# An attention layer on eight cores: x in four lots, three lots' statistics ahead of their normalisation, the unit matrix made on GpSimd

## The chip, the cores and the metric

The kernel runs on the eight cores of one Trainium2 chip. Each core has five engines that run their own instruction lists and wait for each other by semaphores: TensorE (PE, matrix products and transposes into PSUM), VectorE (DVE), ScalarE (ACT), GpSimd (POOL) and SyncE (SP), which here only issues DMAs. ScalarE issues DMAs too. The metric is device time in microseconds (us) of the slowest core; an execution counts as long as its last core takes.

## What is computed

A batch of 2 sequences of 1024 rows with 128 features goes through a layer normalisation without weights, and then through causal attention with 16 heads of 8 features and, beside it, a dense product with weights and inputs rounded to fp8. The result is x + attention + dense.

```python
xn = (x - mean(x)) / sqrt(var(x) + 1e-5)
Q, K, V = heads(xn @ WQ), heads(xn @ WK), heads(xn @ WV)     # 16 heads of 8
score = Q @ K.T / sqrt(8) + causal_mask
score = exp(score - max(score)); score /= sum(score)
att = merge_heads(score @ V) @ WO
y = fp8(xn / s_in) @ fp8(kernel / s_k) * (s_in * s_k)        # bf16 around it
out = x + att + (y + bias)
```

## The kernel before

**Sharing.** Four cores share one sequence. Each takes 256 of its 1024 query rows (every fourth row, `xq`: 2 tiles of 128) and needs all 1024 rows as keys and values (`xk`: 8 tiles, in two halves of 4). So a core normalises ten tiles of x: tiles 0 and 1 are the queries, 2 to 5 K's first half, 6 to 9 K's second half. `CHUNKS` holds these three pieces.

**The front of the program.** SyncE loads xq, the constants (`consts`: unit matrix and head selector) and K's second half; ScalarE loads K's first half, the weights and the masks (`bits`). VectorE takes the statistics (`bn_stats`, `bn_aggr`, L528 and L534) of tiles 0 to 5 in one lot, ScalarE the square roots (`take_std`, L428), VectorE the reciprocals (L540) and five of the six normalised tiles (`normalise_tile`, L290); GpSimd normalises tile 5. TensorE transposes every tile with the unit matrix (`turn_x`, L676), ScalarE copies the transposed tiles to SBUF (`take_xnT`, L433), TensorE multiplies by WQ or WK (`project`, L686 to L690), and ScalarE copies the product to `qk` (`take_qk`, L439 and L441). K's first half is projected in two halves of 256 columns, and VectorE copies the second of them (L563). K's second half follows later, between the first maximum matmuls.

**Three parts.** Queries and keys are split into three bf16 numbers whose sum is the fp32 value. ScalarE rounds the first part (`cut_part(0, n)`, L451), GpSimd subtracts it (`take_rest`, L389), ScalarE rounds the rest (`cut_part(1, n)`), and GpSimd subtracts again (`take_low`, L393). Here n is 0 for the queries, 1 and 2 for the halves of K. Each part is then spread by DMAs into rows of `qt` (queries, six transfers of 64 KB, L299) and `kr` (keys, six transfers of 128 KB for each half, L305), so that one bf16 matmul adds up all products of parts. SyncE issues, in this order: three transfers of the queries' first part, three of the first half's first part, two of its second part, one of the queries' third part, one of the first half's third part; then three of the second half. ScalarE issues two of the queries and four of the second half.

**The maximum and the rest.** The 16 heads run in four groups. For each group ten units `A` compute scores for the row maximum on TensorE (`max_scores`, L751, mask L759), and VectorE reduces them (L584, L580). Group 0 does this in fp32 straight from `qk`, before the spread parts have arrived; groups 1 to 3 use `kr` and `qt`, so the first unit of group 1 waits for all six key transfers of the first half and all query transfers. After that come the scores with the maximum subtracted (L817), the exponential on ScalarE (L496) and the values (L838), woven together in the order that the string `ORDER` writes out by hand.

**What sets the order.** Every engine's list is written by hand; nothing is reordered. An instruction that waits holds everything behind it on its engine, DMA issues on SyncE and ScalarE included.

Of the kernel before, what the change touches and what calls it, by code (L numbers as in the profile page):

```python
# [18 lines left out]
fp32 = mybir.dt.float32  # L19
# [74 lines left out]
CONSTS = {}  # L94
_at = 0
for _name, _width in (("eye", 128), ("heads", J // 2)):
    CONSTS[_name] = slice(_at, _at + _width)
    _at += _width
NCONST = _at

# [53 lines left out]
def layer_kernel(nc, xk, xq, w_in, wf, s_in, s_k, bias, consts_in, bits_in, out):  # L154
    ctx = ExitStack()
    with ctx:
# [7 lines left out]
        consts = sb("consts", [128, NCONST], fp32)  # L164
        bits = sb("bits", [128, 3 * 64], u32)
# [52 lines left out]
        TURN_BANKS = [0, 1, 2]  # L218
        Q_BANK, K_BANKS, K_HALF_BANK, V_BANKS = 3, [0, 1], 6, [7, 3]
        ps_y, ps_attT = ps[:, 0:QT, 0:D], ps[:, QT:2 * QT, 0:128]  # L220

        x_loaded = [sem(f"x_loaded{n}") for n in range(len(CHUNKS))]
        consts_loaded = sem("consts_loaded")
        w_loaded = [sem(f"w_loaded{n}") for n in range(2)]
# [19 lines left out]
        half_projected = sem("half_projected")  # L244
# [3 lines left out]
        qk_half_ready = sem("qk_half_ready")  # L248
# [31 lines left out]
        def const(name):  # L280
            return consts[:, CONSTS[name]]

        def proj(n):
            return ps[:, ([Q_BANK] + K_BANKS)[n], 0:CHUNKS[n][1] * 128]

        strip_eye, mask, ident = (bits[:, 64 * n:64 * (n + 1)].bitcast(bf16) for n in range(3))
        vr_heads = vr[:, :, 0:H * VC].rearrange("p t (h e) -> p t h e", h=H)
# [4 lines left out]
        def load_x(eng, n, src):  # L292
            first, tiles = CHUNKS[n]
            eng.dma_start(xs[:, first:first + tiles, :], src).then_inc(x_loaded[n], 16)
# [50 lines left out]
        def _(pool):  # L345


            pool.memset(kr[:].rearrange("p n a t -> p (n a t)").bitcast(fp32), BF16_ONES).then_inc(rows_set, 1)  # L348
# [3 lines left out]
            pool.wait_ge(rstd_ready, 1)  # L352
# [43 lines left out]
            take_rest(0)  # L396
            take_rest(1)
            take_low(0)
# [16 lines left out]
        def _(act):  # L415
            load_x(act, 1, xk[0])
            for n in range(2):
                act.dma_start(w_sb[:, 2 * n:2 * n + 2, :], w_in[:, 2 * n:2 * n + 2, :]).then_inc(w_loaded[n], 16)
            act.dma_start(bits[:], bits_in).then_inc(bits_loaded, 16)
# [5 lines left out]
            def take_std(n):  # L425
                tiles = slice(LOTS[n].start, LOTS[n].stop)
# [3 lines left out]
            def take_xnT(n):  # L430
                first, tiles = CHUNKS[n]
                act.wait_ge(turned, n + 1)
                act.activation(xnT[:, first * 128:(first + tiles) * 128], ps[:, TURN_BANKS[n], 0:tiles * 128], ACT.Copy  # L433
                               ).then_inc(xnT_ready, 1)

            def take_qk(n):
                act.wait_ge(projected, n + 1)
                if n == 1:
                    act.activation(qk[:, CUTS[1]][:, 0:C // 2], proj(1)[:, 0:C // 2], ACT.Copy).then_inc(qk_ready, 1)  # L439
                else:  # L440
                    act.activation(qk[:, CUTS[n]], proj(n), ACT.Copy).then_inc(qk_ready, 1)  # L441

            def cut_part(p, n):

                if p == 0:
                    act.wait_ge(qk_ready, n + 1)
                    if n == 1:
                        act.wait_ge(qk_half_ready, 1)
# [9 lines left out]
            take_std(0)  # L458
# [489 lines left out]
```

## Time and profile before

| | us |
|---|---|
| median of 3 runs (lowest, highest) | 61.08 (60.88, 61.17) |
| profiled execution | 61.01 |
| its span on core 2, the slowest core | 59.5 |
| spans of the eight cores | 58.6 to 59.5 |
| busy on core 2: TensorE, VectorE, ScalarE, GpSimd | 51.1, 38.4, 32.6, 28.6 |

The span runs from a core's first to its last instruction; 1.5 us of the profiled execution lie around it. Busy time alone doesn't tell what ends last: TensorE is busy for 86% of the span, but much of that is in stages in which it is handed its work by others. All rows below are of core 2 unless another core is named; each core's own timeline starts at its own zero.

### The profile page before, as it was taken

What the parts mean: (1) busy time and instruction counts of PE and PEld (TensorE: products, weight loads), DVE (VectorE), ACT (ScalarE), POOL (GpSimd) and SP (SyncE); (2) the same over time, 40 slices, a digit from 0 to 9 for tenths busy, and PEclk for the clock granted to TensorE, in tenths of its full rate; (3) what the DMA queues carried; (4) which work ended last, traced back from release to release, by engine and by line L of the source; (5) the groups of instructions that cost most, each with busy time, mean ns of one, the idle gap of its engine ahead of it and who ended that gap; (6) DMA issues with size and microseconds to landing.
All of it is one profiled execution on the core that took longest, in us unless ns stands there. A gap on an engine that the chain in (4) does not pass through costs nothing.

```text
span 59.5 us, 2454 instructions; the slowest of 8 cores (58.6 to 59.5 us)
## 1 busy us (share of the span) xinstructions
PE 51.1 (86%) x896; PEld 26.1 (44%) x896; DVE 38.4 (65%) x119; ACT 32.6 (55%) x50; POOL 28.6 (48%) x43
## 2 busy tenths in 40 slices
PE   0999888599998998989999899999979999993720
PEld 0333155232133766736455463465436555551410
DVE  1609595858929668799999499993955712612230
ACT  0090228646170943559944589486969469962300
POOL 4999130465707487778786888887000040000000
PEclk9999999999999999999999999999999999999985
DMA  0298632047572997000000000000000000000003
GB/s 0 52 288 101 213 63 52 4 98 185 140 203 61 248 256 154 0 11 0 0 11 0 6 0 11 0 0 11 0 0 11 0 0 6 11 0 0 0 0 88
DMA packets 4459, 3.40 MB, mean 57 GB/s; under 512 B 992, under 2 KB 4192, under 8 KB 4448
## 3 DMA queue, kind: packets, MB, share of 16 engines
q1 hardware_dynamic: 3008, 1.97, 13.5%
q10 hardware_dynamic: 1440, 1.28, 9.8%
q8 instruction: 7, 0.11, 0.9%
q14 instruction: 4, 0.03, 0.3%
HBM read 1.15 MB, written 0.13 MB: 22 GB/s over the span
## 4 chain that ended last, share of the span: by engine, by line
PE 53%; SPq 13%; DMA 11%; DVE 6%; issue 6%; ACT 5%; DVEq 0%; ACTq 0%
PE ps L838 17%; PE ps L817 11%; PE ps L751 10%; SPq L305 6%; SPq L299 6%; DMA kr<-parts 6%; DMA xs<-xq 5%; PE ps L759 2%; DVE stats L528 2%; DVE xn L290 2%; PE ps L697 2%; PE ps L771 2%; PE ps L795 2%; PE ps L826 2%; PE ps L881 1%
## 5 line engine op out<-in xcount | busy, mean ns | idle before, releaser
L584 DVE TENSOR_REDUCE half_max<-ps 128x1 f32<-128x512 f32 (+1 forms) x32 | 19.7, 651 | 4.8 <-PE ps L759 3.2
L496 ACT ACTIVATE probs<-ps 128x1024 f32<-128x1024 f32 (+1 forms) x20 | 18.2, 938 | 5.9 <-PE ps L826 5.8
L838 PE MATMUL ps<-probs,vr 128*32 128x256 f32 (+7 forms) x256 | 11.4, 293 | 0.1
L751 PE MATMUL ps<-kr,qt 64*32 64x512 bf16 (+3 forms) x144 | 8.0, 330 | 0.4 <-DMA kr<-parts 0.4
L751 PE MATMUL ps<-qk,q_first 64*32 64x512 f32 (+3 forms) x96 | 7.5, 490 | 0.9 <-DVE qk L563 0.7
L817 PE MATMUL ps<-qz,kr 64*128 64x256 bf16 (+7 forms) x128 | 7.4, 225 | 0.5 <-ACT qz L507 0.5
L666 PE MATMUL ps<-idle 128*128 128x512 bf16 x14 | 5.6, 581 | 1.6 <-DVE idle L517 1.6
L759 PE MATMUL ps<-bits 64*32 64x128 bf16 (+1 forms) x96 | 5.8, 234 | 0.3 <-issue 0.3
L838 PEld LDWEIGHTS ps<-probs,vr 128*32 128x32 f32 x256 | 4.8, 109 | 2.8 <-issue 1.4
L389 POOL TENSOR_TENSOR rest<-qk,parts 128x512 f32<-128x512 f32 (+1 forms) x3 | 3.0, 999 | 5.4 <-ACT parts L451 5.4
L817 PEld LDWEIGHTS ps<-qz,kr 64*128 64x128 bf16 x128 | 3.2, 94 | 5.2 <-issue 5.0
L580 DVE TENSOR_REDUCE half_max<-ps 128x2 f32<-128x256 f32 (+1 forms) x8 | 4.4, 555 | 1.2 <-PE ps L759 1.0
L751 PEld LDWEIGHTS ps<-kr,qt 64*32 64x32 bf16 x144 | 2.9, 89 | 3.9 <-issue 2.2
L826 PE MATMUL ps<-bits 64*128 64x128 bf16 (+1 forms) x40 | 4.2, 205 | 0.0
L751 PEld LDWEIGHTS ps<-qk,q_first 64*32 64x32 f32 x96 | 2.2, 105 | 4.2 <-issue 4.0
L666 PEld LDWEIGHTS ps<-idle 128*128 128x128 bf16 x14 | 1.9, 138 | 4.8 <-issue 4.8
L393 POOL TENSOR_TENSOR parts<-rest,parts 128x512 bf16<-128x512 f32 (+1 forms) x3 | 3.0, 994 | 1.9 <-ACT parts L451 1.9
L348 POOL MEMSET kr<- 128x4096 f32 x1 | 3.5, 3511 | 0.4 <-POOLq L885 0.4
L411 POOL TENSOR_TENSOR dense_bias<-dense,bias_sb 128x256 bf16<-128x256 bf16 x1 | 0.7, 667 | 5.9 <-DVE dense L635 5.9
L433 ACT ACTIVATE xnT<-ps 128x512 f32<-128x512 f32 (+1 forms) x3 | 1.6, 526 | 3.5 <-PE ps L676 3.5
L528 DVE BATCH_NORM_STATS2 stats<-xs 128x6 f32<-128x128 f32 x10 | 2.1, 276 | 1.8 <-DMA xs<-xq 1.8
L759 PEld LDWEIGHTS ps<-bits 64*32 64x32 bf16 x96 | 2.6, 92 | 1.3 <-issue 1.2
(89 smaller groups left out, 72.0 us busy)
## 6 DMA issues: line engine op xcount, KB each, us to landing
kr<-parts SPq DMA_DIRECT2D x8, 128.0 KB, 3.3
kr<-parts ACTq DMA_DIRECT2D x4, 128.0 KB, 3.3
xs<-xk ACTq DMA_DIRECT2D x1, 256.0 KB, 3.4
w_sb<-w_in ACTq DMA_DIRECT2D x2, 128.0 KB, 6.0
xs<-xk SPq DMA_DIRECT2D x1, 256.0 KB, 6.1
qt<-parts SPq DMA_DIRECT2D x4, 64.0 KB, 2.0
xs<-xq SPq DMA_DIRECT2D x1, 128.0 KB, 3.2
qt<-parts ACTq DMA_DIRECT2D x2, 64.0 KB, 3.1
```

What stands on the lines that cost most here:

```text
L299: eng.dma_start(qt[i:128:8, :, :].rearrange("p a t -> p (a t)"), parts[:, p, 0:SQ]).then_inc(q_loaded, 16)
L305: eng.dma_start(kr[i:128:8, n, :, :].rearrange("p a t -> p (a t)"), parts[:, p, CUTS[n + 1]]).then_inc(k_loaded[n], 16)
L348: pool.memset(kr[:].rearrange("p n a t -> p (n a t)").bitcast(fp32), BF16_ONES).then_inc(rows_set, 1)
L496: act.activation(probs[:, n % P_RING, :].rearrange("p (n c) -> p n c", n=J)[:, :, 0:used], ps_scores[:, n % S_RING, :, :].rearrange("p b ( ...
L580: return dve.tensor_reduce(flat[:, ends[0]:ends[1] + 1:ends[1] - ends[0]], bank[:, 0:2 * 128 * pieces[0][3]].rearrange("p (u k) -> p u k", ...
L584: last = dve.tensor_reduce(flat[:, at:at + 1], bank[:, col:col + 128 * tiles], AX.X, ALU.max, negate=True)
L666: pe.matmul(ps[:, 7, :], idle[:, 0:128], idle[:], start=True, stop=True)
L751: last = pe.matmul(bank[STRIP * n:STRIP * (n + 1), col:col + tiles * 128], queries, keys, start=(m == 0), stop=not masked and m == len(pie ...
L759: last = pe.matmul(diagonals if apart > 128 else diagonals.rearrange("p (u c) -> p u c", u=count), strip_eye[rows, 0:STRIP], mask[rows, :] ...
L817: pe.matmul(banks[:, h, at:at + width(t)], tile_keys(2 * g + a, t)[rows], qz[rows, 2 * g + a, STRIP * t:SQ], start=(at == 0), stop=False, ...
L826: last = pe.matmul(diagonals, mask[rows, :], strip_eye[rows, 0:2 * pieces * STRIP].rearrange("p (a u c) -> p a u c", a=2, u=pieces), start ...
L838: last = pe.matmul(ps_out[32 * j:32 * j + 32, STRIP * t:SQ], vr[:, t, VC * (J * g + j):VC * (J * g + j) + VW], probs[:, n % P_RING, at:at ...
```

## The change

x is loaded and normalised in four lots instead of three loads and two lots: the queries, two lots of two tiles for K's first half, and K's second half. K's first half is loaded by ScalarE (its first two tiles) and SyncE (the other two). VectorE takes statistics and aggregates of three lots before the first reciprocal; then it normalises the three lots. Each lot has its own transposed copy, projection and copy to `qk`, all on ScalarE; VectorE's copy of half the keys is gone. The unit matrix is no longer loaded: GpSimd makes it at its start (a memset and an `affine_select`), ahead of its other memsets. The head selector is part of `bits`, which SyncE now loads behind x. The weights come in three transfers instead of two. GpSimd normalises tile 3 instead of tile 5, subtracts the queries twice before it goes on to the keys, and waits for VectorE's nine normalised tiles ahead of that. TensorE runs 13 instead of 14 idle products at the start and three of 256 columns behind the projections.

```diff
-WARM = 14
+WARM = 13
+LOTS = [(0, QT), (QT, 2), (QT + 2, 2), (QT + KT // 2, KT // 2)]
 CHUNKS = [(0, QT), (QT, KT // 2), (QT + KT // 2, KT // 2)]
-LOTS = [range(0, QT + KT // 2), range(QT + KT // 2, NT)]
-POOL_TILES = [QT + 3]
+LOTS_OF = [1, 3, 4]
+POOL_TILES = [QT + 1]
...
         def _(sp):
             load_x(sp, 0, xq)
-            sp.dma_start(consts[:], consts_in).then_inc(consts_loaded, 16)
-            load_x(sp, 2, xk[1])
+            load_x(sp, 2, xk[0][:, 2:4, :])
+            load_x(sp, 3, xk[1])
+            sp.dma_start(bits[:], bits_in).then_inc(bits_loaded, 16)
...
         def _(pool):
+            pool.memset(eye[:], 1.0).then_inc(eye_set, 1)
+            pool.wait_ge(eye_set, 1)
+            pool.affine_select(out=eye[:], in_=eye[:], pattern=[[-1, 128]], compare_op=ALU.is_equal, fill=0.0, base=0,
+                               channel_multiplier=1).then_inc(eye_set, 1)
...
-            pool.wait_ge(rstd_ready, 1)
+            pool.wait_ge(rstd_ready, 2)
             normalise_tile(pool, POOL_TILES[0]).then_inc(xn_ready_pool, 1)
...
             take_rest(0)
+            take_low(0)
+            pool.wait_ge(xn_ready, NT - len(POOL_TILES))
             take_rest(1)
-            take_low(0)
             take_low(1)
...
         def _(act):
-            load_x(act, 1, xk[0])
-            for n in range(2):
-                act.dma_start(w_sb[:, 2 * n:2 * n + 2, :], w_in[:, 2 * n:2 * n + 2, :]).then_inc(w_loaded[n], 16)
-            act.dma_start(bits[:], bits_in).then_inc(bits_loaded, 16)
+            load_x(act, 1, xk[0][:, 0:2, :])
+            act.dma_start(w_sb[:, 0:1, :], w_in[:, 0:1, :]).then_inc(w_loaded[0], 16)
+            act.dma_start(w_sb[:, 1:2, :], w_in[:, 1:2, :]).then_inc(w_loaded[1], 16)
+            act.dma_start(w_sb[:, 2:4, :], w_in[:, 2:4, :]).then_inc(w_loaded[2], 16)
...
         def _(pe):
+            def keep_warm(count):
+                for _ in range(count):
+                    pe.matmul(ps[:, A_BANK + A_RING - 1, 0:C // 2], idle[:, 0:128], idle[:, 0:C // 2], start=True, stop=True)
...
-            pe.wait_ge(consts_loaded, 16)
+            pe.wait_ge(eye_set, 2)
             turn_x(0)
             turn_x(1)
             project(0)
+            turn_x(2)
             project(1)
+            project(2)
+            keep_warm(3)
             pe.wait_ge(bits_loaded, 16)
```

Two lists show what moved. The first is VectorE's, from its first statistic to the head selection of the queries (`q_first`). Before:

```order
L528 BN_STATS stats<-xs 128x6 x6
L534 BN_AGGR moments<-stats 128x2 x6
L540 RECIPROCAL rstd<-std 128x6
L290 TENSOR_SCALAR xn<-xs,moments,rstd 128x128 x5
L528 BN_STATS stats<-xs 128x6 x4
L534 BN_AGGR moments<-stats 128x2 x4
L559 TENSOR_SCALAR q_first<-qk,consts 128x256 x2
```

And now, up to the same place:

```order
L519 BN_STATS stats<-xs 128x6 x2
L525 BN_AGGR moments<-stats 128x2 x2
L519 BN_STATS stats<-xs 128x6 x2
L525 BN_AGGR moments<-stats 128x2 x2
L519 BN_STATS stats<-xs 128x6 x2
L525 BN_AGGR moments<-stats 128x2 x2
L531 RECIPROCAL rstd<-std 128x2 x2
L281 TENSOR_SCALAR xn<-xs,moments,rstd 128x128 x3
L531 RECIPROCAL rstd<-std 128x2
L281 TENSOR_SCALAR xn<-xs,moments,rstd 128x128 x2
L519 BN_STATS stats<-xs 128x6 x4
L525 BN_AGGR moments<-stats 128x2 x4
```

The six statistics of the first three lots come in three pairs, and all of them still stand ahead of the first normalisation.

The second is ScalarE's, from its first square root to its first query transfers (`qt<-parts`). Here `parts<-qk 128x256` is the rounding of the queries' first part, for which SyncE's first transfer waits. Before:

```order
L428 ACTIVATE std<-moments,eps 128x6
L433 ACTIVATE xnT<-ps 128x256
L433 ACTIVATE xnT<-ps 128x512
L441 ACTIVATE qk<-ps 128x256
L428 ACTIVATE std<-moments,eps 128x4
L451 ACTIVATE parts<-qk 128x256
L439 ACTIVATE qk<-ps 128x256
L451 ACTIVATE parts<-qk 128x512
L451 ACTIVATE parts<-rest 128x256
L299 DMA qt<-parts 16x8x256 x2
```

Now:

```order
L425 ACTIVATE std<-moments,eps 128x2 x3
L429 ACTIVATE xnT<-ps 128x256 x2
L433 ACTIVATE qk<-ps 128x256
L429 ACTIVATE xnT<-ps 128x256
L433 ACTIVATE qk<-ps 128x256
L425 ACTIVATE std<-moments,eps 128x4
L433 ACTIVATE qk<-ps 128x256
L441 ACTIVATE parts<-qk 128x256
L441 ACTIVATE parts<-qk 128x512
L441 ACTIVATE parts<-rest 128x256
L290 DMA qt<-parts 16x8x256 x2
```

The queries' rounding stood behind the copy of their projection and one square root; it now stands behind the copies of both lots of K's first half as well.

## Rows read from the trace of the kernel before

**Rows 1.** Page, part 4: shares of the chain that ended last, by engine

```profile
PE 53%; SPq 13%; DMA 11%; DVE 6%; issue 6%; ACT 5%; DVEq 0%; ACTq 0%
```

**Rows 2.** Chain in order of time: start us, us, what

```profile
1.07 3.21 DMA xs<-xq
...
10.71 0.62 SPq L299
...
14.19 1.31 SPq L305
...
16.90 1.78 SPq L299
...
18.77 3.54 DMA kr<-parts
```

**Rows 3.** TensorE's timeline: start us, us, instruction xcount [idle before <-releaser]

```profile
8.97 0.67 PE L690 MATMUL ps<-xnT,w_sb 128*128 128x256 f32 x2
...
11.66 1.41 PE L751 MATMUL ps<-qk,q_first 64*32 64x512 f32 x16 [0.68 <-DVE qk L563]
...
21.02 1.16 PE L697 MATMUL ps<-w_sb,xnT 128*128 128x128 f32 x8
22.55 0.74 PE L751 MATMUL ps<-kr,qt 64*32 64x512 bf16 x12 [0.37 <-DMA kr<-parts]
```

**Rows 4.** TensorE's timeline on core 6 (first two) and core 5 (last two)

```profile
21.93 0.61 PE L751 MATMUL ps<-kr,qt 64*32 64x512 bf16 x12
...
25.29 0.39 PE L817 MATMUL ps<-qz,kr 64*128 64x256 bf16 x4
...
22.34 0.69 PE L751 MATMUL ps<-kr,qt 64*32 64x512 bf16 x12 [0.29 <-DMA kr<-parts]
...
25.55 0.39 PE L817 MATMUL ps<-qz,kr 64*128 64x256 bf16 x4 [0.21 <-ACT qz L507]
```

**Rows 5.** VectorE's timeline, statistics to normalisation

```profile
4.38 1.26 DVE L528 BATCH_NORM_STATS2 stats<-xs 128x6 f32<-128x128 f32 x6 [1.76 <-DMA xs<-xq]
5.74 0.51 DVE L534 BATCH_NORM_AGGREGATE moments<-stats 128x2 f32<-128x6 f32 x6
6.75 0.19 DVE L540 RECIPROCAL rstd<-std 128x6 f32<-128x6 f32 x1 [0.49 <-ACT std L428]
7.05 1.42 DVE L290 TENSOR_SCALAR xn<-xs,moments,rstd 128x128 f32<-128x128 f32 x5
```

**Rows 6.** DMA issues: queue and count, KB each, us from issue to landing

```profile
xs<-xk ACTq DMA_DIRECT2D x1, 256.0 KB, 3.4
...
xs<-xq SPq DMA_DIRECT2D x1, 128.0 KB, 3.2
...
bits<-bits_in ACTq DMA_DIRECT2D x1, 96.0 KB, 7.4
consts<-consts_in SPq DMA_DIRECT2D x1, 65.0 KB, 5.2
```

**Rows 7.** Quarter microseconds: busy us per engine (instructions), TensorE clock, DMA share, GB/s

```profile
3.50:3.75 0.25, 0.25 (x2) 0.05 (x1) 0.00 (x0) 0.25 (x1) 0.25 (x1) 1.00 0.99 349
...
4.50:4.75 0.25, 0.25 (x2) 0.15 (x1) 0.25 (x2) 0.03 (x1) 0.25 (x2) 1.00 0.20 6
4.75:5.00 0.25, 0.25 (x3) 0.02 (x1) 0.25 (x3) 0.00 (x0) 0.25 (x1) 1.00 0.21 10
```

**Rows 8.** GpSimd's timeline

```profile
1.06 3.51 POOL L348 MEMSET kr<- 128x4096 f32 x1 [0.39 <-POOLq L885]
...
5.60 0.33 POOL L351 MEMSET vr<- 128x128 f32 x1
7.14 0.84 POOL L290 TENSOR_SCALAR xn<-xs,moments,rstd 128x128 f32<-128x128 f32 x1 [1.22 <-DVE rstd L540]
...
12.38 1.17 POOL L389 TENSOR_TENSOR rest<-qk,parts 128x512 f32<-128x512 f32 x1 [0.93 <-ACT parts L451]
...
15.22 1.15 POOL L393 TENSOR_TENSOR parts<-rest,parts 128x512 bf16<-128x512 f32 x1 [1.04 <-ACT parts L451]
```

**Rows 9.** ScalarE's timeline (ACTq: its DMA issues)

```profile
2.49 0.45 ACTq L419 DMA_DIRECT2D bits<-bits_in  x1
...
9.74 0.39 ACT L441 ACTIVATE qk<-ps 128x256 f32<-128x256 f32 x1
...
10.22 0.42 ACT L451 ACTIVATE parts<-qk 128x256 bf16<-128x256 f32 x1
```

**Rows 10.** SyncE's issues on core 2 (first row) and on core 1

```profile
1.53 0.42 SPq L321 DMA_DIRECT2D consts<-consts_in  x1
...
11.39 1.87 SPq L299 DMA_DIRECT2D qt<-parts  x3
...
19.13 3.42 SPq L305 DMA_DIRECT2D kr<-parts  x3
```

More of the change, by code:

```diff
@@ L161, in sem @@
             return ctx.enter_context(nc.semaphore(name))
-        consts = sb("consts", [128, NCONST], fp32)
-        bits = sb("bits", [128, 3 * 64], u32)
+        eye = sb("eye", [128, 128], fp32)
+        bits = sb("bits", [128, 3 * 64 + J // 2], u32)
         idle = sb("idle", [128, C], bf16)
@@ L216, in layer_kernel @@
         ps_out = ps[:, 7, 0:SQ]
[L218 to L219 removed]
+        TURN_BANKS, PROJ_BANKS, V_BANKS = [0, 1, 2, 0], [3, 7, 1, 2], [7, 3]
         ps_y, ps_attT = ps[:, 0:QT, 0:D], ps[:, QT:2 * QT, 0:128]
[L222 to L224 removed]
+        x_loaded = [sem(f"x_loaded{n}") for n in range(len(LOTS))]
+        eye_set = sem("eye_set")
+        w_loaded = [sem(f"w_loaded{n}") for n in range(3)]
         bits_loaded = sem("bits_loaded")
@@ L278, in layer_kernel, with lot @@
         block = ctx.enter_context(nc.Block())
-        def const(name):
-            return consts[:, CONSTS[name]]
         def proj(n):
-            return ps[:, ([Q_BANK] + K_BANKS)[n], 0:CHUNKS[n][1] * 128]
+            return ps[:, PROJ_BANKS[n], 0:LOTS[n][1] * 128]
+        def lot(n):
+            return slice(128 * LOTS[n][0], 128 * sum(LOTS[n]))
         strip_eye, mask, ident = (bits[:, 64 * n:64 * (n + 1)].bitcast(bf16) for n in range(3))
+        heads_of = bits[:, 3 * 64:].bitcast(fp32)
         vr_heads = vr[:, :, 0:H * VC].rearrange("p t (h e) -> p t h e", h=H)
@@ L292, in load_x @@
         def load_x(eng, n, src):
-            first, tiles = CHUNKS[n]
+            first, tiles = LOTS[n]
             eng.dma_start(xs[:, first:first + tiles, :], src).then_inc(x_loaded[n], 16)
@@ L425, in take_std @@
             def take_std(n):
-                tiles = slice(LOTS[n].start, LOTS[n].stop)
+                tiles = slice(LOTS[n][0], sum(LOTS[n]))
                 act.wait_ge(var_ready, n + 1)
@@ L520, in _, with take_stats @@
             dve.memset(qt[:].rearrange("p a t -> p (a t)").bitcast(u32), 0).then_inc(qt_zero, 1)
-            def take_stats(tiles):
-                for t in tiles:
-                    for c, (first, _) in enumerate(CHUNKS):
-                        if t == first:
-                            dve.wait_ge(x_loaded[c], 16)
+            def take_stats(n):
+                dve.wait_ge(x_loaded[n], 16)
+                for t in range(LOTS[n][0], sum(LOTS[n])):
                     last = dve.bn_stats(stats[:, t, :], xs[:, t, :])
-                return last
+                last.then_inc(stats_ready, 1)
             def take_moments(n):
                 dve.wait_ge(stats_ready, n + 1)
-                for t in LOTS[n]:
+                for t in range(LOTS[n][0], sum(LOTS[n])):
                     last = dve.bn_aggr(moments[:, t, :], stats[:, t, :])
@@ L668, in turn_x @@
             def turn_x(n):
-                first, tiles = CHUNKS[n]
+                first, tiles = LOTS[n]
                 for i in range(tiles):
@@ L794, in turn_out @@
                 for t in range(QT):
-                    last = pe.transpose(ps_a[:, u % A_RING, t * 128:(t + 1) * 128], raw[:, g, t * 128:(t + 1) * 128], const("eye"))
+                    last = pe.transpose(ps_a[:, u % A_RING, t * 128:(t + 1) * 128], raw[:, g, t * 128:(t + 1) * 128], eye[:])
                 last.then_inc(bank_ready, 1)
```

105 lines of the change are left out of this document (43 added, 62 removed).

## The prediction, made before the changed kernel ran

> **What bounds the kernel now.** I read first the page's chain that ended last. TensorE has about half of it, but SyncE's queue and the DMAs have 24% [rows 1], which points at the front of the program, where transfers are issued. The chain in order of time shows that front on core 2, the slowest core. It runs from the load of x through statistics and normalisation, then into a run of DMA issues on SyncE's queue that starts at 10.71 us, and from there to TensorE's first use of the spread keys at 22.55 us [rows 2]. These are 10 transfers (three and later one of the queries, six of the keys), and TensorE needs all ten. They are not paced by their data: the queue goes from one issue to the next with no wait in between, but two issues last 1.31 and 1.78 us where their neighbours take some 0.6. So from the first issue to the last it takes 18.77 - 10.71 = 8.06 us, and the last one lands 3.54 us later, at 22.31.
>
> Then I read TensorE's timeline over the same stretch [rows 3]. It starts the first maximum matmuls (group 0) at 11.66 us and works almost without a gap until the value projection that begins at 21.02 for 1.16 us, so it is free at 22.18. It waits 0.37 us for the keys. So **two chains end within 0.4 us of each other** at 22.3: TensorE's group 0, which starts when K's first half is in SBUF, and SyncE's ten transfers, which start when the first rounded part of the queries is written. Core 5 shows the same wait with 0.29 us, and core 6 none [rows 4]. A change that speeds up one chain and delays the other is paid at the later one.
>
> Behind that point the delay is handed on, not quite whole: core 5 starts there 22.34 - 21.93 = 0.41 us behind core 6, and its first scores 25.55 - 25.29 = 0.26 us behind it [rows 4]. So about 0.15 us is absorbed.
>
> **Statistics in lots.** Before, VectorE takes six statistics in 1.26 us and six aggregations in 0.51, then sits 0.49 us until ScalarE's square root is back, and normalises from 7.05 [rows 5]. After, the same twelve instructions come in three lots with two handovers more between them (5.74 - 5.64 = 0.10 each, so 0.2), the square roots of lots 0 and 1 run beside the next lot, and one more reciprocal of some 0.1 stands ahead of the first normalisation. From the first statistic at 4.38: 1.26 + 0.51 + 0.3 for three handovers + 0.3 for two reciprocals and their wait = first normalisation at about 6.8, 0.25 us earlier. But the third lot's reciprocal (0.19 and a wait) goes between normalisations: five of them end at about 6.8 + 1.42 + 0.27 = 8.5, where the five of before ended at 7.05 + 1.42 = 8.47. So the last tiles of K's first half gain nothing by the order.
>
> **Other loads.** Before, xq (128 KB on SyncE) and half of xk (256 KB on ScalarE) are issued together and land after 3.2 and 3.4 us [rows 6]: the smaller one is hardly ahead, so they share the engines. After, only 256 of these 384 KB stand in the first pair. At 349 GB/s [rows 7] the 128 KB less are worth 0.37 us, so I bound x's gain by 0 and 0.4 us. The Trainium skill's page DMA: Bandwidth & Descriptors, section Queues, rings and completion order, says that each DMA engine takes turns between the queues packet by packet. By that rule both first lots land when 256 KB have moved, and the sum would take the whole 0.4; the two landings of rows 6 agree with it. The third lot is now SyncE's second load, issued at 1.53, and VectorE wants it after two lots, at some 5.8 us. The load in that place before (consts) landed 5.2 us after its issue at 1.53, at 6.73, after a stretch from 4.50 to 5.00 in which almost nothing moved [rows 6, 7, 10]. That is the danger of this part (below). The mask (bits) goes to SyncE behind three loads; as ScalarE's fourth it landed at 2.49 + 7.4 = 9.9 [rows 6, 9], and it is wanted at about 9.8, so nothing or 0.1, beside a VectorE that then has time. The weights' first quarter and the absent 65 KB of consts cost nothing: the projection comes after 8.5 us.
>
> **The unit matrix on GpSimd.** It stands ahead of four memsets that run from 1.06 to 5.93 us [rows 8]. The trace has no affine_select. Its bounds are a 0.33 us memset of 128 columns and the 0.84 us tensor_scalar of 128 columns, so with its own memset 0.5 to 1.2 us, and I take 0.9, nearer to the tensor_scalar, as it reads a tile. GpSimd is free at 6.8, about when its tile (now the fourth, 0.84 us) is ready to start: that tile is done at 7.8, beside VectorE's own third at 7.7. Hidden, but with no slack: if x comes 0.4 us early, this tile takes 0.2 of it back.
>
> **K's first half and the queries on ScalarE.** From the last xn (8.5) TensorE first has the query projection (8.5 to 9.0), then two transposes to 9.55; ScalarE copies at 9.65 (about 0.38, as a copy of that size took before [rows 9]), TensorE projects at 10.17 for 0.67, ScalarE copies at 10.9 for 0.38, and TensorE may start group 0 at 11.45, against 11.66: **0.2 us earlier**, 0.6 with early loads. VectorE's copy of half the keys is gone, and that is where the gain is.
>
> The other side of it: the queries' first rounding (cut_part(0, 0)) was at 10.22, ahead of K's copy [rows 9]. Now it stands behind the transposed copy of the third lot, the second lot's projection copy, a square root and the third lot's projection copy. It starts at 11.2 and ends at 11.6, where it ended at 10.64. SyncE's queue starts with it: **11.69 against 10.71, 0.98 us later**, or 0.57 if x lands 0.4 us earlier. I take 0.75.
>
> **GpSimd's later work.** GpSimd's second subtraction of lot 1 waits for ScalarE's queries first and for VectorE's normalisation. Its rest(1) starts at 13.7 instead of 12.38 and its low part of the keys is written at 16.9 instead of 15.22 + 1.15 = 16.37 [rows 8]. SyncE gets to the transfer of that part only at 19.5, so this costs nothing; only if the queue became 2.6 us faster would it be next. ScalarE's own transfers of K's second half are 0.4 us earlier; they were already in flight beside SyncE's last ones.
>
> **Sum.** SyncE's ten transfers keep their 8.06 + 3.54 us, as they have no wait for data to lose: landing at 22.31 + 0.75 = 23.06. Does the queue's time depend on the hour? Core 1 starts it at 11.39, 0.68 us behind core 2, and issues the last at 19.13 [rows 10]: 7.74 us, the same within the spread, so a late start stays late. TensorE is free at 22.0 and now waits over 1 us. Group 1 starts 0.75 us later, 0.15 is absorbed, so **+0.6 us**. The profiled execution took 61.01 us (span 59.5 and 1.5 around it), the runs' median is 61.08, so I forecast 61.7, and 61.5 to 61.9 from x's two bounds.
>
> **Rivals.** First, that the queue gives the delay back. The two long issues hold 0.7 + 1.2 us of stall. If they come from something other than the queue's own backlog, a later start could pass them by. From 0.75 us recovered, the keys land in time and only TensorE's 0.2 to 0.6 us is left: 60.5 to 61.0, say 60.8, **not slower than before**. For it: the stalls are no data wait. Against: core 1's late start [rows 10]. Chance 0.28.
>
> Second, that the third lot lands as consts did, at 6.73 and not by 5.8. VectorE has put two lots' normalisation behind that lot's statistics, so 0.9 us more falls on everything: start of SyncE's queue at 12.5, 62.5 us. For it: the same place in the queue. Against: it reads the tensor that is already streaming. Chance 0.15.
>
> Third, that GpSimd's unit matrix takes far longer than an elementwise tile (up to the 3.51 us of its longest memset [rows 8]); its tile and all that TensorE has behind it come up to 2 us later; at 0.9 us later, as in the second rival, 62.5 us. Chance 0.07.
>
> **How the numbers follow.** My forecast has 0.50. It is slower but for its early end (0.06 of it counted as no change). The first rival is half faster, half no change; the other two are slower. That gives faster 0.14, same 0.20, slower 0.66, where 0.5% (0.3 us) is about what a measurement of this kernel can tell from no change. The range, 60.8 to 62.6, takes in the middle of the first rival and the second rival's time; it leaves out an early load with a recovered queue, and a unit matrix of several microseconds.
>
> **What would show it.** Right: SyncE's first query transfer after 11.2 us, the last key transfer of the first half about 8 us later, TensorE's row of L744 with kr waiting about 1 us for a DMA, and group 0 starting at 11.0 to 11.5. Wrong: no wait of TensorE there, or long issues that have shrunk. If VectorE waits for x between its second and third lot, the second rival holds; if TensorE waits for GpSimd's xn at the fourth transpose, the third.

## The result, and the profile after

The changed kernel took 61.37 us (median of 20 runs, 61.10 to 61.81), the kernel before 61.03 (20 runs beside it): **ratio 1.0066 [1.0046, 1.0085] (in brackets, here and below, the 95% interval), slower by 0.3 to 0.5 us**. The forecast was 61.7. The sign is right and the size is inside the range, but the place of the loss is only half the one that was named. Some runs of most kernels are disturbed on one half of the chip; ratios and the experiments' times leave them out, but the profiles of e1_round_early, e3_loads_alone, e6_early_fewer and e11_before_keys_late are of such runs.

The profiled execution of the changed kernel took 61.10 us, the quickest of its 20 runs; a second profile of the same kernel (experiment after_again, 61.42 us) stands for the median. Unless another core is named, the rows of after are of core 6, its slowest (span 59.5). All stage times below are medians over the eight cores, in us from the core's own start:

| | before | after | after, second profile |
|---|---|---|---|
| first statistic | 4.34 | 3.93 | 3.95 |
| TensorE starts group 0 | 11.62 | 10.95 | 11.09 |
| TensorE ends group 0 | 20.95 | 20.23 | 20.45 |
| SyncE's queue starts | 10.67 | 11.18 | 11.32 |
| its last transfer for K's first half issued | 18.70 | 18.37 | 18.73 |
| TensorE's first matmul on spread keys | 22.33 | 22.09 | 22.41 |
| its wait there | 0 (0.3 to 0.4 on three cores) | 0.69 (0.2 to 1.1 on all) | 0.74 (on seven) |
| first scores | 25.57 | 25.33 | 25.66 |
| first scores to TensorE's end | 30.89 | 30.94 | 31.04 |

So group 0 ends 0.72 us earlier, and nothing of that is left where the keys are used. VectorE's timeline, which answers to [rows 5], shows the front of it:

```profile
4.09 0.49 DVE L519 BATCH_NORM_STATS2 stats<-xs 128x6 f32<-128x128 f32 x2 [1.48 <-DMA xs<-xq]
...
5.57 0.45 DVE L519 BATCH_NORM_STATS2 stats<-xs 128x6 f32<-128x128 f32 x2
...
6.54 0.86 DVE L281 TENSOR_SCALAR xn<-xs,moments,rstd 128x128 f32<-128x128 f32 x3
...
7.58 0.60 DVE L281 TENSOR_SCALAR xn<-xs,moments,rstd 128x128 f32<-128x128 f32 x2
```

The third lot's statistics start at 5.57 with no wait for x. The first normalisation comes 6.54 - 4.09 = 2.45 us after the first statistic (7.05 - 4.38 = 2.67 before), the fifth ends 4.09 us after it, exactly as before (8.47 - 4.38). Lots alone gain a first tile and no last one.

GpSimd's timeline, which answers to [rows 8]:

```profile
1.06 0.20 POOL L340 MEMSET eye<- 128x128 f32 x1 [0.38 <-POOLq L878]
1.41 0.29 POOL L342 TENSOR_SCALAR_AFFINE_SELECT eye<-eye 128x128 f32<-128x128 f32 x1
1.65 3.51 POOL L344 MEMSET kr<- 128x4096 f32 x1
...
6.71 0.94 POOL L281 TENSOR_SCALAR xn<-xs,moments,rstd 128x128 f32<-128x128 f32 x1 [0.20 <-DVE rstd L531]
...
12.86 0.67 POOL L389 TENSOR_TENSOR parts<-rest,parts 128x256 bf16<-128x256 f32 x1 [0.65 <-ACT parts L441]
```

The unit matrix takes GpSimd's first 1.65 - 1.06 = 0.59 us. On this core its tile still waits 0.20 us for VectorE; on four others GpSimd goes straight on to the tile at 6.4 us. TensorE waits for that tile on no core, so the unit matrix is hidden.

The chain in order of time, where [rows 2] had the run of issues from 10.71 on, now names ScalarE and GpSimd first:

```profile
10.83 0.42 ACT parts L441
...
15.52 1.17 POOL parts L389
16.70 0.04 issue
16.74 2.06 SPq L290
...
18.89 3.60 DMA kr<-parts
...
22.73 0.72 PE ps L744 x12
```

The step over GpSimd is a coincidence of times. The issue at 16.74 sends the queries' third part, which GpSimd wrote from 12.86 to 13.53 (the last row of its timeline above). The L389 in the chain writes the keys' third part and happens to end at 16.69, beside the end of the issue before. On every core this issue follows the one before by the usual 0.1 us. What the transfers wait in is therefore SyncE's own queue, as before; data holds it once, at the seventh issue, by some 0.2 us (15.46 on this core, behind ScalarE's second rounding of the keys).

SyncE's issues on the same core and TensorE's timeline beside them ([rows 10, 3]) follow. The last row of SyncE's holds the last transfer for K's first half and two of the second half (two, not three, in both kernels):

```profile
11.31 1.90 SPq L290 DMA_DIRECT2D qt<-parts  x3
13.36 3.27 SPq L296 DMA_DIRECT2D kr<-parts  x5
16.74 2.06 SPq L290 DMA_DIRECT2D qt<-parts  x1
18.89 2.55 SPq L296 DMA_DIRECT2D kr<-parts  x3
```

```profile
11.08 1.29 PE L744 MATMUL ps<-qk,q_first 64*32 64x512 f32 x16 [0.30 <-ACT qk L433]
...
20.49 1.16 PE L688 MATMUL ps<-w_sb,xnT 128*128 128x128 f32 x8
22.73 0.72 PE L744 MATMUL ps<-kr,qt 64*32 64x512 bf16 x12 [1.09 <-DMA kr<-parts]
```

The first eight issues go out 16.74 - 11.31 = 5.43 us after the start, where core 2 of before needed 16.90 - 10.71 = 6.19. Then one issue lasts 2.06 us where its like takes 0.53 to 0.63, and the last transfer lands 3.60 us after it goes out. In the last 0.8 us of the long issue hardly anything moves. The stretches of half a microsecond on core 6 (busy us by engine, clock, DMA share, GB/s) show it:

```profile
17.50:18.00 0.50, 0.50 (x12) 0.02 (x3) 0.50 (x2) 0.02 (x1) 0.34 (x1) 1.00 0.68 193
18.00:18.50 0.50, 0.25 (x10) 0.18 (x8) 0.50 (x2) 0.00 (x0) 0.50 (x1) 1.00 0.02 4
18.50:19.00 0.50, 0.50 (x18) 0.36 (x16) 0.50 (x1) 0.09 (x1) 0.32 (x1) 1.00 0.36 72
```

The second place was not in the prediction. On all eight cores of both profiles TensorE now waits 0.38 us at 46 to 47 us for VectorE's copy of the last group's queries; before, it waits there on no core. VectorE's and TensorE's timelines of after on core 4:

```profile
46.25 0.69 DVE L305 CAST qz<-ps 128x512 bf16<-128x512 f32 x1 [1.13 <-PE ps L842]
```

```profile
45.35 0.42 PE L772 MATMUL ps<-bits,max_parts 128*64 128x64 bf16 x16
...
47.19 0.40 PE L810 MATMUL ps<-qz,kr 64*128 64x256 bf16 x4 [0.38 <-DVE qz L305]
```

Its input (L772) is done at 45.35 + 0.42 = 45.77; the copy starts 0.48 us later, though VectorE has nothing else. On core 0 of before the same copy starts 0.10 us after its input's end (44.97 + 0.44 = 45.41); TensorE's row and VectorE's:

```profile
44.97 0.44 PE L779 MATMUL ps<-bits,max_parts 128*64 128x64 bf16 x16
```

```profile
45.51 0.69 DVE L314 CAST qz<-ps 128x512 bf16<-128x512 f32 x1 [0.69 <-PE ps L779]
...
48.24 0.19 DVE L643 TENSOR_TENSOR att<-ps,sums_inverse 128x32 f32<-128x32 f32 x1
48.65 0.19 DVE L643 TENSOR_TENSOR att<-ps,sums_inverse 128x32 f32<-128x32 f32 x1 [0.22 <-issue]
```

Before has a gap that nothing explains too, of 0.22 us, but between two instructions that nobody waits for. In both kernels one packet of an instruction queue (q14) moves some 0.65 us after the late instruction starts: at 46.91 in after, at 49.29 in before. And in both, on all eight cores, the late instruction is the 188th that VectorE's trace records, waits included. The change adds seven records (222 in all, 215 before), and so the copy, the 181st of before, is now the 188th. The theory that the runs had to try: **the gap belongs to a place in VectorE's program**, and the change, which puts more instructions ahead of that place, has moved it under a copy that TensorE waits for.

### The profile page after: what moved, and what is told of

Its sections match the earlier page's. It is cut to its first block, busy times and chain, and to the rows that moved or that the text cites. A ratio compares the mean times of both kernels' runs of the same rounds, so it can differ in the third digit from the quotient of the medians.

```text
span 59.5 us, 2469 instructions; the slowest of 8 cores (58.4 to 59.5 us)
## 1 busy us (share of the span) xinstructions
PE 50.5 (85%) x898; PEld 26.3 (44%) x898; DVE 39.5 (66%) x120; ACT 33.6 (56%) x54; POOL 29.3 (49%) x45
## 4 chain that ended last, share of the span: by engine, by line
PE 64%; ACT 7%; DMA 6%; issue 6%; SPq 4%; POOL 3%; DVE 3%; ACTq 2%; DVEq 0%; POOLq 0%
PE ps L831 16%; PE ps L810 11%; PE ps L744 10%; PE ps L664 9%; DMA kr<-parts 6%; SPq L290 3%; ACT parts L441 2%; PE ps L681 2%; ACTq L290 2%; PE ps L752 2%; POOL parts L389 2%; PE ps L688 2%; PE ps L674 2%; PE ps L764 2%; PE ps L819 2%
## 5 line engine op out<-in xcount | busy, mean ns | idle before, releaser
L744 PE MATMUL ps<-qk,q_first 64*32 64x512 f32 (+3 forms) x96 | 6.9, 490 | 0.6 <-ACT qk L433 0.3
L389 POOL TENSOR_TENSOR parts<-rest,parts 128x512 bf16<-128x512 f32 (+1 forms) x3 | 3.0, 995 | 2.4 <-ACT parts L441 2.4
L681 PE MATMUL ps<-xnT,w_sb 128*128 128x256 f32 (+1 forms) x8 | 3.0, 462 | 1.0 <-ACT xnT L429 0.9
L281 DVE TENSOR_SCALAR xn<-xs,moments,rstd 128x128 f32<-128x128 f32 x9 | 2.9, 384 | 0.5 <-DVE rstd L531 0.3
```

Of the source, the lines that this page charges most:

```text
L389: pool.tensor_tensor(parts[:, 2, CUTS[n]], rest[:, CUTS[n]], parts[:, 1, CUTS[n]], ALU.subtract).then_inc(part_ready[2], 1)
L681: pe.matmul(proj(n), w_sb[:, min(n, 1), :], xnT[:, lot(n)], start=True, stop=True).then_inc(projected, 1)
L744: last = pe.matmul(bank[STRIP * n:STRIP * (n + 1), col:col + tiles * 128], queries, keys, start=(m == 0), stop=not masked and m == len(pie ...
```

## The experiments

Twelve kernels ran in three batches, each batch on one chip. The kernel before took 60.6 to 61.4 us on the first, 60.9 to 61.5 on the second and 61.4 to 62.3 on the third, so the third batch is read mainly within itself. Ratios are to the kernel before on the same chip; the changed kernel itself ran again only on the first.

### The changed kernel again

> The changed kernel itself once more, for a trace beside those of the other runs. Theory: 0.3 to 0.4 us above the kernel before; TensorE waits for the keys on most cores by 0.5 to 1 us.

61.44 us, ratio 1.0074 [1.0039, 1.0109]. The loss is real and repeats; its profile is the third column above.

### The early rounding put back

```diff
             take_qk(0)
+            cut_part(0, 0)
             take_xnT(2)
...
             take_qk(2)
-            cut_part(0, 0)
             cut_part(0, 1)
```

> The changed kernel with one call moved: the rounding of the queries' first part, cut_part(0, 0), again right behind the copy of their projection. Theory (the loss is the late start of SyncE's ten transfers): the queue starts about 1.5 us earlier, at 9.7 instead of 11.2; it then waits for the keys' rounding at about 12.0, so the keys land about 1.2 us earlier; group 0 starts 0.3 us later, as the third lot's copy stands behind the rounding. TensorE's wait for the keys goes from 0.7 us to nothing, and the time falls by 0.4 to 0.6 us, to 60.8 or 60.9. Rival (the loss comes from the loads, from GpSimd or from the tail): the time stays within 0.15 us of 61.4.

60.79 us, ratio 0.9953 [0.9913, 0.9994]: 0.65 below the changed kernel on the same chip, and below the kernel before. The queue starts at 10.00 instead of 11.18, the last transfer for K's first half is issued at 17.20, and no core waits for keys. In between the queue now waits 0.5 to 1.2 us for the keys' second rounding. SyncE's issues on core 2:

```profile
12.50 4.14 SPq L296 DMA_DIRECT2D kr<-parts  x5
16.74 0.55 SPq L290 DMA_DIRECT2D qt<-parts  x1
17.39 4.16 SPq L296 DMA_DIRECT2D kr<-parts  x3
```

The issue that lasted 2.06 us lasts 0.55, on all eight cores. The stall has moved into the last three: on six cores it is the first of them, the last that TensorE needs, which now takes 1.15 to 1.50 us, but goes out so early that its keys are there in time. The price is small: group 0 starts at 11.64 instead of 10.95, but lasts 8.71 instead of 9.28, since TensorE no longer waits in it for ScalarE's transposed copy, and ends at 20.36 instead of 20.23. The copy at 46 us stays late: TensorE waits 0.38 us for it on every core.

### The rounding late, in the kernel before

```diff
             take_std(1)
-            cut_part(0, 0)
             take_qk(1)
+            cut_part(0, 0)
             cut_part(0, 1)
```

> The kernel before with one call moved: cut_part(0, 0) behind the copy of the first half of K's projection instead of ahead of it. Nothing else is late by it: that copy waited for TensorE anyway. Theory: SyncE's queue starts 0.7 us later, the keys land 0.7 us later, TensorE waits up to 0.7 us where most cores waited not at all, and the time rises by 0.4 to 0.6 us, to about 61.5. Rival (the queue makes up a late start by shorter issues): the time stays at 61.0.

61.65 us, ratio 1.011 [1.005, 1.0169]. The time is about the expected one, by another way. The queue starts 0.68 us later, yet the last needed issue goes out at 17.83, 0.87 earlier than before, and no core waits for keys: of the two theories it is the rival's mechanism that the profile shows. The loss is on VectorE. Its timeline and GpSimd's, core 2:

```profile
11.54 2.82 DVE L290 TENSOR_SCALAR xn<-xs,moments,rstd 128x128 f32<-128x128 f32 x4
```

```profile
12.49 1.16 POOL L389 TENSOR_TENSOR rest<-qk,parts 128x512 f32<-128x512 f32 x1 [0.23 <-ACT parts L451]
13.61 0.67 POOL L393 TENSOR_TENSOR parts<-rest,parts 128x256 bf16<-128x256 f32 x1
```

Beside GpSimd's subtractions the four normalisations take 2.82 us instead of 1.11, and TensorE waits twice 0.33 us for them. So this run doesn't price the late queue; it shows what the wait for VectorE's normalisation, which the change puts ahead of GpSimd's second subtraction, keeps away.

### The loads and the unit matrix alone

```diff
             load_x(sp, 0, xq)
-            sp.dma_start(consts[:], consts_in).then_inc(consts_loaded, 16)
+            sp.dma_start(xs[:, QT + 2:QT + 4, :], xk[0][:, 2:4, :]).then_inc(x_loaded[1], 16)
             load_x(sp, 2, xk[1])
+            sp.dma_start(bits[:], bits_in).then_inc(bits_loaded, 16)
...
-                            dve.wait_ge(x_loaded[c], 16)
+                            dve.wait_ge(x_loaded[c], 32 if c == 1 else 16)
```

with the changed kernel's weights, unit matrix and heads table, in the order of before.

> The kernel before with the loads of the change alone: K's first half in two loads on two queues, the unit matrix on GpSimd, masks behind x on SyncE, weights in three pieces; statistics, projection and GpSimd's later order as before. Theory: x is there 0.4 us earlier, both chains start 0.4 us earlier, and the time falls by 0.3 to 0.4 us, to about 60.7. Rival (the loads themselves cost, or spread the cores): 61.0 to 61.4.

61.20 us, ratio 1.0049 [1.0006, 1.0091], so the rival's time. Here VectorE wants both halves of K's first half after two tiles. Core 6:

```profile
3.77 0.49 DVE L534 BATCH_NORM_STATS2 stats<-xs 128x6 f32<-128x128 f32 x2 [1.15 <-DMA xs<-xq]
5.57 0.87 DVE L534 BATCH_NORM_STATS2 stats<-xs 128x6 f32<-128x128 f32 x4 [1.31 <-DMA xs<-xk]
```

It waits 1.31 us on this core and 0.40 on core 0; five of the eight cores wait. In the order of before these loads do not pay; the order in lots asks for the late one last.

### GpSimd in the order of before

```diff
             take_rest(0)
-            take_low(0)
-            pool.wait_ge(xn_ready, NT - len(POOL_TILES))
             take_rest(1)
+            take_low(0)
             take_low(1)
```

> The changed kernel with GpSimd's steps in their former order (both second subtractions, then both third terms) and without its wait for VectorE's normalisation. Theory 'GpSimd and VectorE get in each other's way': GpSimd's second subtraction of K's first half starts about 12.5 us, beside VectorE's four normalisations of K's second half; these take 1.5 to 2.8 us for the four instead of 1.1 to 1.5, group 0's end, TensorE's transposes of that half and the score groups come later, and the time rises to 61.5 to 62.0 us (changed kernel: 61.4). Rival 'the order costs nothing': K's second low part comes some 0.5 us earlier or later without anyone waiting for it, the normalisation keeps its time, and the time stays at 61.3 to 61.5 us.

61.26 us, ratio 1.0017 [0.9974, 1.0061]. The clash is there: the four normalisations take 2.39 us on core 0 (1.57 in after) and TensorE waits 0.55 us for the last one, in place of the 0.57 for ScalarE's copy. The time does not rise. SyncE's ninth issue, the long one of after, takes 0.53 to 0.55 us on seven of eight cores; there the tenth or eleventh is now the long one (1.7 to 2.3 us), but the tenth, the last that TensorE needs, goes out at 17.45 instead of 18.37, and six cores no longer wait for keys. That this pays for the clash is argued from one profile. Each theory was half right: the first had the clash and missed the time, the rival had the time and missed that the normalisation is slowed.

### Three waits fewer on VectorE

```diff
-                dve.wait_ge(max_zero, 1)
+                if g == 0:
+                    dve.wait_ge(max_zero, 1)
```

> The changed kernel, but VectorE waits for the zeroed rows of max_parts only in head group 0 and not again in groups 1, 2 and 3: three waits fewer in VectorE's program between 22 and 45 us, nothing else. Theory 'instruction fetch': VectorE's last copy of the grouped queries (about 46 us) starts 0.4 to 0.5 us after its input is there because VectorE is out of instructions at that point of its program, which the change has moved by a few instructions; three fewer put that point behind the copy, the copy starts at once, TensorE's 0.38 us of waiting for qz disappears on all eight cores, the stretch from the first score to the end falls from 30.9 to about 30.55 us and the time to 61.0 to 61.1 us. Rival 'the late queue is the whole loss': the three waits were long fulfilled and cost nothing; the time stays at 61.3 to 61.5 us, and the copy still starts late.

The stretch answered, the time did not. The copy is now the 185th record, TensorE waits for it on none of the eight cores, and from the first scores to the end it takes 30.58 instead of 30.94. VectorE's timeline on core 0:

```profile
46.12 0.69 DVE L305 CAST qz<-ps 128x512 bf16<-128x512 f32 x1 [0.83 <-PE ps L773]
```

But 61.73 us, ratio 1.011 [1.0043, 1.0176]: in this profile SyncE's long issue lasts 1.95 to 2.85 us and TensorE waits 1.20 us for keys. The waits that were taken out all lie behind that place in the program, so the edit is not seen to cause it; the gain of 0.36 us is shown by the stretch and not by the time.

### The same place moved in the kernel before

```diff
                 dve.tensor_tensor(scale_both[:], scales[:, 0:1], scales[:, 1:2], ALU.mult).then_inc(factors_ready, 1)
+                for n in range(7):
+                    dve.memset(pad[:, n:n + 1], 0)
```

> The kernel before with seven more VectorE instructions, each writing one column of a spare tile, put where VectorE waits about 1 us for TensorE (near 17 us), far ahead of the copy in question. Theory 'instruction fetch': the point at which VectorE runs out of instructions moves seven places forward in its program, from the normalised sums of head group 0 (near 48 us) to the last copy of the grouped queries (near 45.5 us); that copy starts 0.4 to 0.5 us late, TensorE waits 0.3 to 0.4 us for qz, and the time rises to 61.3 to 61.4 us with no other part of the change in it. Rival 'nothing depends on the place in the program': 0.5 us of work in an idle stretch costs nothing and the time stays at 61.0 to 61.1 us.

61.77 us, ratio 1.0092 [1.005, 1.0135]. Seven instructions of 0.16 us in all, in a stretch in which VectorE waits 0.89 us anyway, make the kernel before slower, and the copy 29 us later starts late on every core:

```profile
16.68 0.16 DVE L575 MEMSET pad<- 128x1 f32 x7
17.72 1.16 DVE L587 TENSOR_REDUCE half_max<-ps 128x1 f32<-128x512 f32 x2 [0.89 <-PE ps L762]
...
46.41 0.69 DVE L315 CAST qz<-ps 128x512 bf16<-128x512 f32 x1 [1.06 <-PE ps L852]
```

```profile
47.36 0.39 PE L820 MATMUL ps<-qz,kr 64*128 64x256 bf16 x4 [0.38 <-DVE qz L315]
```

The packet of q14 comes at 47.09 on this core, again 0.68 us after the copy's start, and the copy is the 188th record again, on all cores. No part of the change is in this kernel, so the late copy comes from the count of instructions ahead of it. Why the chip stops there, for want of instructions as the theory has it or otherwise, is not shown. TensorE waits 0.38 us on all eight cores. The loss in time, 0.0092 x 61 = 0.56 us, has an interval from 0.3 to 0.8, and the copy alone need not be all of it: in this profile the first scores also come 0.13 us later than in before, with waits of 0.3 to 0.6 us for keys on four cores.

### Both: early rounding, fewer waits

The edits of e1_round_early and e5_fewer_waits together.

> The changed kernel with two edits: ScalarE's rounding of the queries stands ahead of the copy of K's first half again (as in e1_round_early), and VectorE waits for the zeroed rows of max_parts in head group 0 alone (as in e5_fewer_waits). If both causes hold and lie one behind the other, they add up: 60.8 us less 0.35 us, that is 60.4 to 60.5 us, with no wait of TensorE for keys at 21.5 us and none for qz at 46 us. If the late copy of qz costs nothing, the time stays at 60.8 us, that of e1_round_early.

60.47 us, ratio 0.9898 [0.9824, 0.9973]. By the interval it beats the kernel before, and the time is the one expected if the two causes add up, but both rest on two runs out of six. The long issue is back on four cores (1.45 to 2.62 us), so the early rounding alone does not rule it out.

### ScalarE's transfers of K's second half later

```diff
             cut_part(0, 2)
-            spread_keys(act, 0, 1, [0, 1])
             cut_part(1, 2)
+            spread_keys(act, 0, 1, [0, 1])
```

> The changed kernel, but ScalarE issues its first two transfers of K's second half (wanted only after 25 us) behind its rounding of the second part, at about 19.1 us instead of 17.2 to 17.7. Theory 'ScalarE's transfers get in ahead': SyncE's last transfer of K's first half is stuck behind ScalarE's two, which come 0.86 us after SyncE's issue of the queries' third part; with them out of the way that issue lasts 0.53 us instead of 1.6 to 2.1, the last transfer that TensorE needs goes out 6.0 us after the queue's start instead of 7.1 to 7.6, TensorE's wait for keys (0.2 to 1.1 us on every core) is gone, the first scores come 0.6 us earlier, and the time falls by 0.5 to 0.6 us against the changed kernel, to 60.8 us or 0.997 of the kernel before. Rival 'SyncE's queue stalls on its own backlog': the long issue stays at 1.5 us or more, the wait stays, and the time stays at 1.005 to 1.008 of the kernel before.

61.07 us, ratio 0.9885 [0.9812, 0.9959] to that chip's kernel before, which took 61.65 there. As the changed kernel did not run on this chip, what the edit gains over it is read from the profile: first scores at 25.16, 0.17 and 0.50 earlier than in the two profiles of after. Of the theory one half falls: SyncE's issue still lasts 1.7 to 2.4 us on all eight cores, though ScalarE's two now come 2.2 us after it begins. TensorE's wait nevertheless goes on five cores (0.4 to 0.6 on three). Core 0's issues and stretches show how, and below them the same stretches of after on core 0:

```profile
16.33 2.03 SPq L290 DMA_DIRECT2D qt<-parts  x1
18.45 2.58 SPq L296 DMA_DIRECT2D kr<-parts  x3
```

```profile
18.50:19.00 0.50, 0.50 (x32) 0.40 (x20) 0.18 (x2) 0.50 (x1) 0.00 (x0) 1.00 0.07 18
19.00:19.50 0.50, 0.50 (x19) 0.37 (x16) 0.50 (x2) 0.14 (x1) 0.22 (x1) 1.00 0.54 135
19.50:20.00 0.50, 0.50 (x16) 0.20 (x8) 0.32 (x1) 0.01 (x1) 0.50 (x1) 1.00 0.55 117
```

```profile
18.50:19.00 0.50, 0.50 (x31) 0.40 (x20) 0.18 (x2) 0.49 (x1) 0.00 (x0) 1.00 0.97 256
19.00:19.50 0.50, 0.50 (x19) 0.37 (x16) 0.50 (x2) 0.48 (x2) 0.22 (x1) 1.00 0.95 233
19.50:20.00 0.50, 0.50 (x16) 0.21 (x8) 0.33 (x1) 0.50 (x1) 0.50 (x1) 1.00 1.06 304
```

In after ScalarE's 256 KB help to fill the DMA engines from 18.5 on, and the keys issued at 18.28 are used at 21.96, 3.68 us later. With ScalarE's out of the way the keys issued at 18.45 are there by 21.17 at the latest, 2.72 us; on the three cores that still wait it takes 2.9 to 3.1 us, against 3.6 to 3.8 on the seven cores of after that stall. **The landing was the part that ScalarE's transfers cost; the long issue was not.**

### The same, with fewer waits, with the early rounding, and in the kernel before

> e8_keys_late and e5_fewer_waits together: the whole front of the changed kernel is left as it is, the wait for keys and the late copy of the grouped queries are both taken away. If these two are what eats the change's gain, the time is 0.6 + 0.35 us below the changed kernel: 60.4 us, 0.990 to 0.992 of the kernel before. If the stall of the copy was hidden by something that now comes through, it stays at 0.996 to 0.998.

> e9_keys_late_fewer with ScalarE's rounding of the queries ahead of its copy of K's first half again (as in e1_round_early). SyncE's queue then starts about 1.2 us earlier but group 0 about 0.7 us later. If no transfer is waited for any more in e9, the early queue is worth nothing and the later group 0 costs up to 0.5 us: 60.6 to 60.9 us, 0.993 to 0.998. If the early rounding was itself worth 0.6 us (as the time of e1_round_early suggests), it is below e9: 60.2 us, 0.987.

> The kernel before with the same move of ScalarE's two transfers as in e8_keys_late. There SyncE's long issue starts before ScalarE's come, and TensorE waits for keys on three cores only, by 0.3 to 0.4 us. Theory: SyncE's queue gets shorter by about 1 us (last first-half transfer 6.5 us after its start instead of 7.8), but TensorE's group 0 sets the end there, so the time moves by 0 to -0.2 us (0.996 to 1.000 of the kernel before). Rival 'the move is worth the same anywhere': 0.5 to 0.6 us, 0.990 to 0.992.

Medians of this batch: 61.07 (e8), 61.06 (e9), **60.52 (e10)**, 60.97 (e11). e9's copy is on time, yet four of its cores still take 30.9 us from the first scores on and the time stays that of e8: there the 0.36 us are not in the time. What holds these four is named in the next section: TensorE's last products at the lower clock on two, its stop of 0.30 us near 43 us on the other two. e10 has all three edits and is the best, ratio 0.9798 [0.9745, 0.9851] on that chip, its runs between 60.33 and 60.69: the queue starts at 10.12, no core waits for the first keys, and the first scores come at 24.90 against 25.18 in e9. So the early rounding is worth 0.5 us even with the transfers moved, near the second of the two expectations; 0.28 of it shows in the first scores. In e11 no core waits for keys and the first scores come at 25.55 (25.57 in before), so its front is hardly changed, as the theory had it. Its ratio, 0.986 [0.9798, 0.9922], goes with the rival (the move is worth the same anywhere) or beyond it, but its size is doubtful, as the kernel before took 0.7 us more on this chip than on the first. This stays open.

## Why the prediction was right, and where it was wrong

**Statistics in lots: right.** First normalisation forecast 0.25 us earlier, measured 0.22; no gain for the fifth, measured none.

**Loads: right.** x comes 0.41 us earlier, the upper of the two bounds. One profile's median does not settle that alone: the first statistic comes at 3.9 to 4.4 us in the ten profiles with the loads of the change and at 4.3 to 4.5 in the four with those of before. The Trainium skill's rule of turns by packet (DMA: Bandwidth & Descriptors, Queues, rings and completion order) would have the upper bound too. The second rival, a late third lot, falls: on core 6 that load lands 3.9 us after its issue, and VectorE doesn't wait. e3_loads_alone shows that it was near: an order that asks for it earlier waits 0.3 to 1.3 us on five cores.

**Unit matrix: right, 0.59 us for the 0.9 taken**, and hidden. The third rival falls.

**Group 0 and the queue's start: right.** 0.67 us earlier (forecast 0.2, or 0.6 with early loads); the queue 0.51 later (0.57 with early loads).

**GpSimd's later work and ScalarE's transfers: the place was costed at nothing, and one of them costs.** GpSimd's is free, as said. ScalarE's own transfers of K's second half "were already in flight beside SyncE's last ones", said the prediction; in after they are in flight beside the one that TensorE waits for, and e8_keys_late shows that they cost its landing 0.7 to 1 us. Their lead over it (medians) is 0.5 us in before, 1.0 in after, and none in e8_keys_late.

**The failed step is the sum: that the ten transfers keep their 8.06 + 3.54 us.** The first part is shorter: from the first issue to the last 7.82 us before (median of the cores), 7.11 after (7.34 in the second profile), 6.5 in e2_round_late. Of the two long issues one is gone: the sixth, 1.0 to 1.9 us before, takes 0.6. So the queue gave back what it lost, as the first rival had it: the last issue goes out 0.33 us earlier and the keys are used 0.24 us earlier (second profile: 0.08 later), not 0.75 later. Core 1's late start [rows 10], taken as proof that a late start stays late, was one core that stalled in the same two places; which issue stalls, and for how long, changes with small shifts of the rest. TensorE does wait for keys on all cores, 0.69 us where over 1 was forecast, but that wait eats the 0.72 us that group 0 had gained. It does not add to the time before.

**What the prediction missed** is the copy at 46 us. TensorE waits 0.38 us for it on all eight cores, and on none before; e5_fewer_waits takes it out of the change and e7_before_padded puts it into the kernel before. In the second profile the first scores come 0.09 us later than before and the stretch behind them takes 0.15 more. That the stretch does not grow by the whole 0.38 lies in before. Three of its cores take 30.46 us for it, and against these the 30.94 of after are 0.48 more. One takes 30.79 and four about 31.05: on core 2 TensorE idles 0.31 us near 43 us, waiting for nothing that the profile shows, and on cores 3, 6 and 7 its last products take 0.3 us longer. Core 3 of before, and below it core 0:

```profile
55.12 1.20 PE L881 MATMUL ps<-w_sb,attT 128*128 128x128 f32 x4
```

```profile
55.19 0.85 PE L881 MATMUL ps<-w_sb,attT 128*128 128x128 f32 x4
```

The granted clock of these products is 0.50 on core 3, the lower of the two levels (1.2 GHz), and 1.00 on core 0 (2.4 GHz). In the 2 us before them TensorE had waited 0.54 and 0.57 us on core 3, 0.54 and 0.56 on core 0. In the first profile of after no core has the idle 0.3 us or the lower clock; in the second, four cores have one of them.

So the loss is two things: a gain of 0.7 us that is used up at the keys, and up to 0.4 us in the tail. 61.37 against 61.7 is near for a sum whose main term was wrong, and that is partly luck: the delay of the keys that the sum adds is not there, and a copy that it does not have makes up for it.

**Open:** what makes SyncE's issue last 1.6 to 2.9 us. It is not a wait for data that an engine has still to write (on core 6 its part was written at 13.53, its issue begins at 16.74), and not ScalarE's issues (e8_keys_late). In its last 0.8 us on core 6 the DMA engines are nearly empty (share 0.02 from 18.0 to 18.5, 0.68 just before), so if it waits for earlier transfers, it is let go well after they have moved; no run tells that apart. As the ninth issue it comes on 14 of 16 cores of after and, with the same spacing of SyncE's first eight, on one of e4_pool_order.

## What to carry to other kernels

When a chain is made earlier and a second one ends beside it, ask of the second not only when it starts, but what else moves in its last microseconds: an unneeded transfer that is started earlier can take the bandwidth of the needed one, and here holding it back showed no cost. A step that feeds the queue (a rounding of 0.4 us) belongs ahead of a step that feeds an engine which will wait for that queue anyway. And where a change adds or removes instructions on an engine, look in the new trace for gaps that no wait explains, even far behind the change.

## What the runs showed of the hardware that was not expected

- VectorE starts one instruction 0.2 to 0.4 us late with nothing to wait for, and it is the same one by count: the 188th of its records in before, in after and in e7_before_padded, on all cores. Seven instructions of 0.16 us in all, 29 us ahead, put a copy there for which TensorE then waited 0.38 us. A packet of the instruction queue q14 follows 0.6 to 0.95 us after the late instruction starts.
- VectorE is slowed beside GpSimd: four normalisations of 128x128 take 1.11 us alone and 2.82 beside two of GpSimd's elementwise steps, which keep their 1.16 and 0.67.
- An issue on SyncE's queue can last 2 us and more, its last 0.8 us with nearly empty DMA engines; issues beside it take 0.6. Which issue it is differs between runs: the ninth in after, the tenth or eleventh in e1_round_early and mostly in e4_pool_order.
- TensorE's last products of a run took 0.85 us at the full granted clock and up to 1.20 at the lower level, on some cores of before and on none in the first profile of after.
